# Attention score maxima as operand rows filled by DMA, and an MLP quantisation with tokens on partitions

### What is the reference?

```python
def cross_attention(q, k, v):            # 16 heads of 16, 128 queries, 128 keys
    scores = jnp.einsum('bhqd,bhkd->bhqk', q, k)
    attn = jax.nn.softmax(scores, axis=-1)
    return jnp.einsum('bhqk,bhkd->bhqd', attn, v)

def act_quant(x):
    scale = 127.0 / jnp.clip(jnp.max(jnp.abs(x), axis=-1, keepdims=True), 1e-05)
    return jnp.clip(jnp.round(x * scale), -128, 127) / scale

def _L1_ffn_ref(x, w1, conv_w, conv_b, w2):      # hidden width 1024
    h = bit_linear(x, w1)                        # act_quant(x) @ weight_quant(w1).T
    h = depthwise_conv1d(h.transpose(0, 2, 1), conv_w, conv_b)
    h = h.transpose(0, 2, 1)
    h = jax.nn.silu(h)
    return bit_linear(h, w2)

x = x + _L0_attn_ref(_layernorm(x), ...)     # a: window attention
x = x + _L0_xattn_ref(_layernorm(x), ...)    # b: masked cross attention
x = x + _L0_ffn_ref(_layernorm(x), ...)      # f: slots
x = x + _L1_attn_ref(_layernorm(x), ...)     # 1: causal attention
x = x + _L1_xattn_ref(_layernorm(x), ...)    # x: cross attention
x = x + _L1_ffn_ref(_layernorm(x), ...)      # g: MLP
```

### What was edited?

In blocks b and x the three bf16 parts of the maxima become three more rows of the query operand, written by a DMA for each sequence, against three rows of ones in the key operand, and the one-hot matmul before each score matmul goes. The split and its transpose are done for each sequence. Block 1 keeps its one-hot matmuls, with another arrangement of the 96 entries. In block g the hidden values are transposed so that tokens stand on partitions; the maximum, scale and rounding are done there, and the rounded bf16 values are transposed back. The order strings are new on all engines (left out here).

```diff
@@ -1032,32 +1030,21 @@
             yield from taps_vector(e, c, k, i - 1)
     yield from taps_vector(e, c, k, HT // 2 - 1)
 
-    cv = t["cv"]
-    yield from peak_vector(e, c, HT // 2 - 1)
-    e.wait_ge(*dve("g_ax3"))
-    e.tensor_tensor(flat(t["amx"]), flat(t["peak"][:, 0]), flat(t["peak"][:, 1]), ALU.max).then_inc(*done("g_ax"))
-    yield
-    e.wait_ge(*pe("g_aT"))
-    e.tensor_reduce(qs[:, 4, :], ps[:, 0, 0:N].rearrange("p (b f) -> p b f", b=B), AX.X, ALU.max).then_inc(*done("g_ah"))
-    e.wait_ge(*dve("g_ah"))
-    e.tensor_scalar(qs[:, 4, :], qs[:, 4, :], 2e-5, None, ALU.max).then_inc(*done("g_clh"))
-    e.wait_ge(*dve("g_clh"))
-    e.reciprocal(qs[:, 5, :], qs[:, 4, :]).then_inc(*done("g_rch"))
-    e.tensor_scalar(qs[:, 7, :], qs[:, 4, :], k["w2t_back"][:, 0:1], None, ALU.mult).then_inc(*done("g_bkh"))
-    e.wait_ge(*dve("g_rch"))
-    e.tensor_scalar(qs[:, 6, :], qs[:, 5, :], 127.0, None, ALU.mult).then_inc(*done("g_sch"))
-    yield
-    e.wait_ge(*pe("g_sb"))
-    for b in range(B):
-        e.tensor_tensor(cv[:, :, b, :], cv[:, :, b, :], spread(ps[:, 1, T * b:T * b + T], 1, HT), ALU.mult).then_inc(*done(f"g_mu{b}"))
-        yield
-    for b in range(B):
+    for b in range(B):
+        e.wait_ge(*pe(f"g_t{b}"))
+        e.tensor_reduce(qs[:, 4, b:b + 1], flat(ps), AX.X, ALU.max, apply_absolute_value=True).then_inc(*done(f"g_ah{b}"))
+        e.wait_ge(*dve(f"g_ah{b}"))
+        e.tensor_scalar(qs[:, 5, b:b + 1], qs[:, 4, b:b + 1], 2e-5, 1.0 / 127, ALU.max, ALU.mult).then_inc(*done(f"g_zh{b}"))
+        e.wait_ge(*dve(f"g_zh{b}"))
+        e.reciprocal(qs[:, 6, b:b + 1], qs[:, 5, b:b + 1]).then_inc(*done(f"g_sch{b}"))
+        e.tensor_scalar(qs[:, 7, b:b + 1], qs[:, 5, b:b + 1], k["w2t_back"][:, 0:1], None, ALU.mult).then_inc(*done(f"g_bkh{b}"))
+        yield
         e.wait_ge(*act(f"g_ro{b}"))
-        e.tensor_scalar(t["hq"][:, :, b, :], cv[:, :, b, :], -ROUND, None, ALU.add).then_inc(*done(f"g_r2{b}"))
+        e.tensor_scalar(t["hqT"][:, b], t[f"ro{b}"], -ROUND, None, ALU.add).then_inc(*done(f"g_r2{b}"))
         yield
     for b in range(B):
         e.wait_ge(*pe(f"g_o{b}"))
-        e.wait_ge(*dve("g_bkh"))
+        e.wait_ge(*dve(f"g_bkh{b}"))
         e.scalar_tensor_tensor(out=x[:, b, :], in0=ps[:, b, 0:D], scalar=qs[:, 7, b:b + 1], in1=x[:, b, :], op0=ALU.mult,
                                op1=ALU.add).then_inc(*done(f"y{b}"))
         yield
...
-
-
-def peak_vector(e, c, i):
-
-    t, dve, done = c.t, c.dve.at, c.dve.now
-    e.wait_ge(*c.act.at(f"g_ab{i}"))
-    if i == 1:
-        one, two = t["size"][:, 0:2], t["size"][:, 2:4]
-    else:
-        e.wait_ge(*dve(f"g_ax{i - 1}"))
-        one, two = t["peak"], t["size"][:, 2 * (i % 2):2 * (i % 2) + 2]
-    e.tensor_tensor(flat(t["peak"]), flat(one), flat(two), ALU.max).then_inc(*done(f"g_ax{i}"))
     yield
 
...
@@ -1174,9 +1146,10 @@
 def softmax_scalar(e, c, tag):
 
     t, ps, pe, done = c.t, c.ps, c.pe.at, c.act.now
-    e.wait_ge(*pe(f"{tag}_mT"))
-    e.copy(t["mT"], ps[0:3 * H * B, 0, :].bitcast(BF16)[:, 0:T]).then_inc(*done(f"{tag}_mT"))
-    yield
+    for b in range(B):
+        e.wait_ge(*pe(f"{tag}_mT{b}"))
+        e.copy(t["mT"][:, b], ps[0:3 * H * B, 0, :].bitcast(BF16)[:, 0:T]).then_inc(*done(f"{tag}_mT{b}"))
+        yield
     for u in range(2 * B):
         b = u // 2
...
         e.activation(flat(t["th"][:, i % 2]), flat(t["cv"][:, 2 * i:2 * i + 2]), ACT.Tanh, scale=0.5).then_inc(*done(f"g_th{i}"))
-
-    def size(i):
-        first = 0 if i == 1 else 2 * i
-        at = 0 if i == 1 else 2 * (i % 2)
-        e.wait_ge(*dve(f"g_si{i}"))
-        if i > 1:
-            e.wait_ge(*dve(f"g_ax{1 if i == 2 else i - 2}"))
-        e.activation(flat(t["size"][:, at:at + 2 * i + 2 - first]), flat(t["cv"][:, first:2 * i + 2]), ACT.Abs).then_inc(*done(f"g_ab{i}"))
 
     for i in range(HT // 2):
...
@@ -1330,17 +1295,15 @@
         if i:
             gate(i - 1)
             yield
-        if i > 1:
-            size(i - 1)
-            yield
     gate(HT // 2 - 1)
     yield
-    size(HT // 2 - 1)
-    yield
-    for b in range(B):
-        v = t["cv"][:, :, b, :]
-        e.wait_ge(*dve(f"g_mu{b}"))
-        e.activation(v, v, ACT.Identity, bias=k["rounder"][:, 0:1]).then_inc(*done(f"g_ro{b}"))
+    for b in range(B):
+        e.wait_ge(*dve(f"g_sch{b}"))
+        e.activation(t[f"ro{b}"], flat(ps), ACT.Identity, scale=t["qs"][:, 6, b:b + 1], bias=k["rounder"][:, 0:1]).then_inc(*done(f"g_ro{b}"))
+        yield
+    for b in range(B):
+        e.wait_ge(*pe(f"g_q{b}"))
+        e.copy(t["hq"][:, :, b, :], ps[:, b, :].bitcast(BF16).rearrange("p (m t) -> p m t", t=T)).then_inc(*done(f"g_hq{b}"))
         yield
 
 
...
@@ -1404,42 +1367,50 @@
     return mm
 
 
+def maxima_tensor(e, c, tag, k, b):
+
+    e.wait_ge(*c.pool.at(f"{tag}_m3_{b}"))
+    e.transpose(c.ps[:, 0, :].bitcast(BF16)[0:3 * H * B, 0:T], flat(c.t["m3"][:]), k["ident_bf"][:]).then_inc(*c.pe.now(f"{tag}_mT{b}"))
+
+
 def softmax_tensor(e, c, tag, k, masked=False):
 
-    t, ps, act, dve, pool, done = c.t, c.ps, c.act.at, c.dve.at, c.pool.at, c.pe.now
-    k["need"](e, k["pos_at"]("of_max"))
+    t, ps, act, dve, done = c.t, c.ps, c.act.at, c.dve.at, c.pe.now
     for name, _ in TERMS:
         e.wait_ge(c.spread[name], c.spread_count(tag))
+    e.wait_ge(c.spread["one"], 32 if masked else 48)
     if masked:
         e.wait_ge(c.spread["mask"], 16)
-        e.wait_ge(c.spread["one"], 16)
     else:
         e.wait_ge(*act(f"{tag}_v"))
     for v in range(2 * B):
         if v:
             e.wait_ge(*dve(f"{tag}_mx{2 * v - 1}"))
+        if v == 2 * B - 1:
+            e.wait_ge(*act(f"{tag}_mT0"))
         for i, mm in scores(e, c, v, ROWS + masked):
             mm.then_inc(*done(f"{tag}_s{2 * v + i}"))
         yield
-    half = ps[:, 0, :].bitcast(BF16)
-    e.wait_ge(*pool(f"{tag}_m3"))
-    e.transpose(half[0:3 * H * B, 0:T], flat(t["m3"][:]), k["ident_bf"][:]).then_inc(*done(f"{tag}_mT"))
-    yield
-    rows = ROWS + masked
+        if v == 2 * B - 2:
+            e.wait_ge(*dve(f"{tag}_mx{2 * v}"))
+            maxima_tensor(e, c, tag, k, 0)
+            yield
+    maxima_tensor(e, c, tag, k, 1)
+    yield
+    rows = MAX_ROW[tag] + 3
     for u in range(2 * B):
         b, o = u // 2, u % 2
         if u == 0:
-            e.wait_ge(*act(f"{tag}_mT"))
+            e.wait_ge(*act(f"{tag}_mT1"))
         else:
             e.wait_ge(*act(f"{tag}_ex{u - 1}" if o else f"{tag}_ou{b - 1}"))
+        if o == 0:
+            e.wait_ge(c.spread[f"max{b}"], 16 if masked else 32)
         for i in range(2):
             for j in range(KT):
                 for x in range(2):
                     h, c0 = 4 * i + 2 * x + o, T * (2 * j + x)
-                    n = KT * B * h + B * j + b
-                    own = k["of_max_bf"][0:3 * H * B, n:n + 1].broadcast_to([3 * H * B, T])
-                    e.matmul(ps[:, i, c0:c0 + T], own, t["mT"], start=True, stop=False)
-                    mm = e.matmul(ps[:, i, c0:c0 + T], t["Sk"][0:rows, h, j, b, :], t["Sq"][0:rows, h, j, b, :], start=False, stop=True)
+                    mm = e.matmul(ps[:, i, c0:c0 + T], t["Sk"][0:rows, h, j, b, :], t["Sq"][0:rows, h, j, b, :], start=True, stop=True)
         mm.then_inc(*done(f"{tag}_t{u}"))
         yield
         if o:
...
@@ -1666,19 +1637,24 @@
                 mm = e.matmul(ps[:, i % 2, N * x:N * x + N], k["w1t"][:, c0:c0 + 128], flat(t["xqT"][:, j]), start=(j == 0), stop=(j == KT - 1))
         mm.then_inc(*done(f"g_h{i}"))
         yield
-    e.wait_ge(*dve("g_ax"))
-    for b in range(B):
-        mm = e.transpose(ps[:, 0, T * b:T * b + T], t["amx"][:, b, :], k["ident"][:])
-    mm.then_inc(*done("g_aT"))
-    yield
-    e.wait_ge(*dve("g_sch"))
-    for b in range(B):
-        mm = e.matmul(ps[:, 1, T * b:T * b + T], spread(t["qs"][:, 6, b], 1, 128), k["ident"][:], start=True, stop=True)
-    mm.then_inc(*done("g_sb"))
-    yield
+    e.wait_ge(*dve(f"g_si{HT // 2 - 1}"))
+    for b in range(B):
+        if b:
+            e.wait_ge(*act(f"g_ro{b - 1}"))
+        for m in range(HT):
+            mm = e.transpose(ps[:, m // 4, T * (m % 4):T * (m % 4) + T], t["cv"][:, m, b, :], k["ident"][:])
+        mm.then_inc(*done(f"g_t{b}"))
+        yield
+    for b in range(B):
+        e.wait_ge(*act("g_ro1"))
+        e.wait_ge(*dve(f"g_r2{b}"))
+        for m in range(HT):
+            mm = e.transpose(ps[:, b, :].bitcast(BF16)[:, T * m:T * m + T], t["hqT"][:, b, 128 * m:128 * m + 128], k["ident_bf"][:])
+        mm.then_inc(*done(f"g_q{b}"))
+        yield
     k["need"](e, k["ternary_at"]("w2t"))
     for b in range(B):
-        e.wait_ge(*dve(f"g_r2{b}"))
+        e.wait_ge(*act(f"g_hq{b}"))
         for m in range(HT):
             mm = e.matmul(ps[:, b, 0:D], t["hq"][:, m, b, :], k["w2t"][:, D * m:D * m + D], start=(m == 0), stop=(m == HT - 1))
         mm.then_inc(*done(f"g_o{b}"))
...
@@ -1752,11 +1728,11 @@
         yield
 
 
```

(78 more changed lines are left out.)

33 lines of the change are left out of this document (15 added, 18 removed).

### What did one profiled run look like?

The page is one execution under the profiler, slowest core; times in us unless marked ns, Lnnn a source line. Parts: engine busy times, 40 slices in busy tenths (PEclk is TensorE's granted clock), DMA queues, the critical chain, the costliest instruction groups (busy, mean ns, idle before and its releaser), DMA issues.

```text
span 461.1 us, 9011 instructions; the slowest of 8 cores (446.5 to 461.1 us)
## 1 busy us (share of the span) xinstructions
PE 373.4 (81%) x3518; PEld 295.8 (64%) x3518; DVE 349.9 (76%) x784; ACT 253.3 (55%) x425; POOL 162.1 (35%) x257
## 2 busy tenths in 40 slices
PE   0897887687849899999999999999979988833336
PEld 0786556355437787787876788888868777621214
DVE  2558779979999545655789895858357798999987
ACT  2445123325125656466585546463754997988643
POOL 3905200765977633101123303130231322234230
PEclk9999778657866778888899999999998999985557
DMA  7992001142242231000224413041350500000001
GB/s 186 262 297 85 1 1 68 48 139 69 70 131 76 73 105 36 1 1 0 71 68 137 128 46 105 2 138 36 83 160 0 138 3 2 24 0 1 1 0 68
DMA packets 32922, 32.97 MB, mean 71 GB/s; under 512 B 5312, under 2 KB 30880, under 8 KB 32880
## 3 DMA queue, kind: packets, MB, share of 16 engines
q1 hardware_dynamic: 32208, 31.34, 24.0%
q10 hardware_dynamic: 672, 1.07, 1.0%
HBM read 12.40 MB, written 1.05 MB: 29 GB/s over the span
## 4 chain that ended last, share of the span: by engine, by line
PE 50%; DVE 31%; ACT 7%; issue 6%; POOL 3%; DMA 2%; SPq 0%; DVEq 0%; POOLq 0%; ACTq 0%
PE banks L1366 7%; PE banks L1403 4%; PE banks L1521 4%; PE banks L1395 4%; PE banks L1479 3%; DVE chain_m L777 3%; PE banks L1441 3%; PE banks L1383 2%; PE banks L1442 2%; DVE chain_arena L914 2%; PE banks L459 2%; DVE chain_arena L1075 2%; DVE chain_arena L870 2%; PE banks L1496 2%; PE banks L1357 2%
## 5 line engine op out<-in xcount | busy, mean ns | idle before, releaser
L777 DVE TENSOR_REDUCE chain_m<-banks 128x4 f32<-128x512 f32 x64 | 41.5, 685 | 17.6 <-PE banks L1395 17.5
L1751 POOL TENSOR_TENSOR chain_arena<-chain_arena 128x512 bf16<-128x512 f32 x24 | 29.2, 1223 | 50.6 <-ACT chain_arena L1170 50.3
L1185 ACT ACTIVATE chain_arena<-banks 128x1024 f32<-128x1024 f32 x32 | 32.5, 1021 | 12.5 <-PE banks L1442 12.3
L1137 ACT ACTIVATE chain_xn<-chain_xa,chain_nm,chain_rs 128x256 f32<-128x256 f32 x48 | 27.6, 631 | 19.5 <-POOL chain_nm L1736 19.4
L1395 PE MATMUL banks<-chain_arena 96*128 96x128 bf16 (+1 forms) x384 | 32.4, 233 | 6.7 <-issue 4.7
L1441 PE MATMUL banks<-chain_xn,of_max_bf 96*128 96x128 bf16 x256 | 35.4, 233 | 1.3 <-ACT chain_arena L1185 1.1
L1442 PE MATMUL banks<-chain_arena 97*128 97x128 bf16 (+1 forms) x256 | 35.3, 233 | 0.0
L1395 PEld LDWEIGHTS banks<-chain_arena 96*128 96x128 bf16 (+1 forms) x384 | 25.8, 105 | 13.0 <-issue 7.2
L1731 POOL TENSOR_SCALAR chain_ng<-chain_sv 128x2 f32<-128x2 f32 x24 | 5.7, 238 | 78.5 <-DVE chain_sv L768 78.4
L1833 POOL TENSOR_TENSOR chain_arena<-chain_arena 128x256 f32<-128x256 f32 x16 | 18.3, 1146 | 42.2 <-DVE chain_arena L1075 42.2
L1441 PEld LDWEIGHTS banks<-chain_xn,of_max_bf 96*128 96x128 bf16 x256 | 26.8, 106 | 3.9 <-ACT chain_arena L1185 2.1
(11 more groups left out here) (311 smaller groups left out, 1059.6 us busy)
## 6 DMA issues: line engine op xcount, KB each, us to landing
chain_arena<-chain_arena SPq DMA_DIRECT2D x144, 128.0 KB, 2.4
chain_xn<-in_ctx SPq DMA_DIRECT2D x4, 256.0 KB, 5.9
chain_xa<-in_x SPq DMA_DIRECT2D x4, 256.0 KB, 6.3
late<-in_w1t SPq DMA_DIRECT2D x1, 1024.0 KB, 11.8
f_w2t<-in_w2t SPq DMA_DIRECT2D x1, 1024.0 KB, 13.6
out<-chain_xa SPq DMA_DIRECT2D x4, 256.0 KB, 2.2
wqkv0T<-in_wqkv0T ACTq DMA_DIRECT2D x1, 768.0 KB, 7.7
wihT<-in_whh SPq DMA_DIRECT2D x1, 768.0 KB, 8.3
```

The lines of the kernel that those rows point to most:

```text
L777: e.tensor_reduce(m, s.rearrange("p (j o) t -> p j o t", o=2), AX.X, ALU.max, negate=True).then_inc(*c.dve.now(f"{tag}_mx{u}"))
L1137: e.activation(out, source, ACT.Identity, scale=t["rs"][:, b:b + 1], bias=t["nm"][:, b:b + 1]).then_inc(*done(f"{tag}_xn{b}"))
L1185: e.activation(flat(t["p"][:, u % 2]), flat(ps), ACT.Exp, scale=SCALE).then_inc(*done(f"{tag}_ex{u}"))
L1751: e.tensor_tensor(flat(t["P" + name][:, 2]), flat(t["r" + name]), flat(t["P" + name][:, 1]), ALU.subtract).then_inc(*c.pool.now(f"{tag}_{n ...
```

### How fast was the old version?

| what | us |
|---|---|
| median of 3 runs | 462.12 |
| the runs, lowest to highest | 459.23 to 462.15 |
| the profiled execution, its own time | 463.24 |
| span of its slowest core | 461.1 |
| TensorE busy (matmuls) | 373.4 (81%) |
| VectorE busy | 349.9 (76%) |
| ScalarE busy | 253.3 (55%) |
| GpSimd busy | 162.1 (35%) |
| chain of waits: TensorE, VectorE, ScalarE | 50%, 31%, 7% |

### What was predicted before the run?

TensorE was taken to set the time through the middle, with VectorE busier in the tail. 462.1 - 14 (one-hots) + 2 (landings) - 3 (tail) is about 447, with better-filled gaps 445 us, range 431 to 462.

### Faster or slower?

Change in run time: +2.0%.

The changed kernel takes 469.93 us (median of 4 runs) beside 460.68 us for the kernel before on the same chips: ratio 1.0197, 95% interval 1.0114 to 1.0280. It is about 2% slower, where 445 us was forecast.

What follows compares the result with a forecast made beforehand.

Steps and rivals of the forecast that it cites:

- The one-hot matmuls: Attention: dropping 256 matmuls of L1441, busy 35.4 us, saves the 14 us that the chain of waits gives them.
- The DMAs of the maxima: Attention: sixteen DMAs landing about 2.4 us after issue, mostly covered by other chains' scores; 2 us back for uncovered landings.
- VectorE in the MLP: MLP: loses multiplications (9.6 us) and peak maxima (8.1), gains eight reductions (9.7); some 8 us less over four chains.
- The MLP's transposes and serial path: MLP and tail: TensorE 22 us more, mostly where half idle; serial path 3 us against VectorE's 8; gain counted as 3.
- The new orders: All engines: the new orders may fill gaps a little better, taking the sum from about 447 to 445 us.
- The rival in the prediction: Sync's queue exposes half the landings (19 us), tail transposes add 12: 471 us; slower by over 1% given 0.12.

Runs made afterwards that it cites:

- the attention part alone: Kernel before plus only the change in blocks b and x (maxima by DMA, split by sequence), old order, MLP as before: 472.59 us, ratio 1.0282.
- the MLP part alone: Kernel before plus only the second quantisation with tokens on partitions, old order, attention as before: 469.77 us, ratio 1.0238.

### Why was the prediction wrong?

The main cause: the 256 one-hot matmuls that the change takes out of the attention were worth 2.5 us (457.3 us with them alone left out, beside 459.4; 0.6 to 4.4 us by the interval), and what stands in their place costs more. In the order of the kernel before, the split and transpose by sequence cost 6.6 us, the DMAs of the maxima and of the rows of ones 8.8 us and the MLP's second quantisation with tokens on partitions 10.9 us; the whole code cost 23.5 us (482.85 us), and the new orders won back 14.5 of them. 9.0 us remain (469.93 against 460.68 us, ratio 1.0197). How these 9.0 divide in the new orders between attention and MLP was not measured, but for the DMAs, whose removal there gave 3.6 us (465.66 us), which is not clear of noise.

**The one-hot matmuls, forecast at 14 us less: 2.5 us.** This is the step that failed. The prediction set out from the 35.4 us for which their line is busy, and counted as the saving what the chain of waits gave that line, 3% of the span (2.5% before rounding, 11.5 us). The first is too large as a measure of the work. Timeline of TensorE in the kernel before, core 5, start, duration, line:

```profile
160.20 0.22 PE L1442 MATMUL banks<-chain_arena 97*128 97x128 bf16 x1
160.26 0.22 PE L1441 MATMUL banks<-chain_xn,of_max_bf 96*128 96x128 bf16 x1
160.31 0.22 PE L1442 MATMUL banks<-chain_arena 97*128 97x128 bf16 x1
160.37 0.22 PE L1441 MATMUL banks<-chain_xn,of_max_bf 96*128 96x128 bf16 x1
160.43 0.22 PE L1442 MATMUL banks<-chain_arena 97*128 97x128 bf16 x1
```

Each is shown as 0.22 us long, yet the next starts 0.06 us later. The lines L1441 and L1442 alternate, so both groups are booked as busy almost all the time, and their 35.4 and 35.3 us are largely the same microseconds. 256 matmuls at a spacing of 0.058 us are 15 us at the granted full clock. With them alone left out, these lines held TensorE for 17.1 us in place of 31.9 (mean of cores 4 to 7), so 14.8 us of work did go. The Trainium skill says in "Perfetto Trace Analysis", section Identifying the Most-Contended Engine, that the busy share of the matmul row is no good measure of how close a kernel is to roofline, because matmuls are pipelined. This case's trace shows them pipelined, with 0.22 against 0.06 us. The second reading is wrong too, and it is the one that the sum used: of those 15 us only 2.5 came off the end. With the one-hots alone left out TensorE was idle for 102.3 us in place of 94.6, since what the other engines and the fixed order make it wait for is still there, and its other matmuls held it 6.0 us longer, at a granted clock of 0.892 in place of 0.904. The chain of waits shows one path and not how long the next one is.

The work taken out was also replaced. With every microsecond of TensorE counted once, mean of cores 4 to 7, it has a matmul in flight for 355.6 us before and 359.0 us after: the one-hots and their score matmuls went from 31.9 to 18.1 us, the MLP's new transposes brought 15.4, less 6.8 for the old ones, and the rest is spread over other lines, such as the first scores (26.0 to 28.8).

**The DMAs of the maxima, forecast at 2 us more: 8.8 us in the old order, 3.6 in the new ones (not clear of noise).** The forecast counted sixteen DMAs that land in 2.4 us. That landing was read from the DMAs of the query and key rows; for the maxima's the profile gives none. In the old order TensorE did not wait longer for the maxima themselves (4.1 us idle ahead of the second scores with the new DMAs, 4.3 without). In the new orders it waited 1.6 us in all for them to land. What the forecast left out is sync's time to issue them: 0.74 us for each of the 24 new DMAs, eight of which write the rows of ones, and behind them the query and key rows of all chains go out later. With the attention part alone in the old order, TensorE's idle time without a releaser ahead of the first scores was 12.1 us, and 5.3 without the new DMAs (mean of eight cores), and each such wait ended 0.09 to 0.20 us after a row's DMA landed. So the traces point to the issuing; no run changed it alone. Sync also waits in its order for ScalarE's copy of the maxima; that wait was left in when the DMAs were taken out, so its price is not known.

**Left out of the sum: the split by sequence.** The first sequence's maxima are now transposed into a bank that the last scores need, so GpSimd's split, the transpose and ScalarE's copy stand between two groups of scores. With the DMAs left out the attention part took 463.60 us, against 457.25 with the one-hots alone left out; by the ratios that is 6.6 us, and what sync's waits for the copies cost is in it.

**VectorE in the MLP, forecast at 8 us less: right.** Its busy time fell from 349.9 to 341.6 us. The gain did not reach the end. With the MLP part alone VectorE was busy for 342.0 us in place of 348.8 (mean of eight cores), and the kernel still took 10.9 us longer.

**The MLP's transposes and serial path, forecast at a net gain of 3 us: a loss.** The transposes were priced at 22 us more; they take 11.2 and 5.4 us, less 6.8 for the old ones. The 0.275 us each came from groups of four matmuls, three of the four groups at a granted clock of 0.50; in groups of eight, the transposes started 0.22 us apart at that clock and 0.11 at full. The longer serial path was put at 3 us. With the MLP part alone the last chain took 18.9 us from its last gate to its last sum, where it had taken 12.3, so 6.6 us more. In the changed kernel, with its new orders, it takes 13.7, and the whole MLP block of the last chain 3.4 us more than before, where the forecast took 3 off. Chain of waits of the changed kernel at its end (start, us, what):

```profile
454.35 1.14 DVE chain_qs L1035
...
455.91 1.22 ACT chain_arena L1302
...
457.17 0.64 PE banks L1652 x8
...
457.83 1.93 ACT chain_arena L1306 x2
459.75 1.11 ACT chain_arena L1302
...
460.91 0.64 PE banks L1652 x8
...
461.57 1.02 ACT chain_arena L1306
...
462.64 1.98 PE banks L1659 x16
...
464.64 0.48 DVE chain_xa L1048
```

Nearly every step of it is one that the change brought: a reduction of 1,024 elements, a rounding on ScalarE, eight transposes of 0.64 us together, a copy of 1.02 us. Some stand there twice, since the path goes through two chains: the last chain's rounding at 459.75 us comes behind the other chain's two copies in ScalarE's fixed order. With the transposes and copies of the way back left out, the MLP part alone took 466.2 us in place of 469.8, by the ratios 5.4 us less.

**The new orders, forecast at 2 us: 14.5 us**, by the same code in both orders (ratios 1.0512 and 1.0197 to the kernel before). They are a repair of what the new code costs and no gain of their own: the old code in them took 489.7 us, 31.3 us more than in its own. A theory formed after the result, that the new orders had brought the four chains into step and so were the cause, fell with the new code in the old orders, which took 482.85 us. TensorE does wait more in the changed kernel from 120 to 180 us, where it is busy for 40.4 us and was for 47.7 (mean of cores 4 to 7). But the new code in the old orders has it busy for 41.8 us there, so the new orders are not needed for that.

The rival in the prediction, 471 us by exposed landings and transposes on the path, came within 2 us of the time, and the rows that sync's queue holds up were there. That its number fits is in part luck, as its terms were off on both sides: it kept 14 us of gain, which were 2.5, put 19 us on the landings, where all the new DMAs cost 8.8 us in the old order and 3.6 in the new, and 12 us on the transposes, where the last chain's stretch behind its last gate grew by 1.4 us.

### What carries over to other kernels?

Before a change is made to take work off the busiest engine, leave that work out in one run, with nothing in its place: here it was worth 2.5 us in the order at hand, and the replacement cost about 15 in it. Take the busy time of interleaved matmul lines by the spacing of their starts and not by their groups. And in a kernel whose engines all run in one fixed order, price a new hop (split, transpose, copy, or a DMA with the time that it takes to issue) by what stands behind it in that order, and judge code only with an order that was made for it.

### What did the runs show of the hardware that was not expected?

Matmuls of 128 columns in bf16 with 96 or 97 rows, each with another stationary operand, started 0.058 us apart at the full granted clock (median of 2,775 in the kernel before, cores 2 to 7) while each was 0.22 us long and its weight load 0.10 us. The Trainium skill has 55.6 ns between starts for 128 columns on the warm array, in "TensorE: Matmul & The Clock Gate", section Wait — 56ns, not 53.3ns?; the trace is close to it.

Sync took 0.74 us to issue each of the DMAs that write three rows of maxima or of ones, and 0.59 us for each of the 144 of query and key rows.

With 256 matmuls left out and nothing else changed, the granted clock was lower: 0.892 in place of 0.904 over the run, and from 360 to 380 us 0.88 in place of 0.98 (cores 4 to 7).

In the tail TensorE's granted clock stood at the lower of its two levels (0.50) from 410 to 440 us in the kernel before and from 420 to 440 us in the changed one (core 5 of either). It was busy there for 2.0 to 4.9 of each 10 us.
